# A graph network with expert layers: stages written out, and the last stage's data fetched and prepared in earlier stages

**Profiler page.** The page is one execution under the profiler, slowest core; times in us unless marked ns, Lnnn a source line. Parts: engine busy times, 40 slices in busy tenths (PEclk is TensorE's granted clock), DMA queues, the critical chain, the costliest instruction groups (busy, mean ns, idle before and its releaser), DMA issues. The chain is left out here.

```text
span 2803.8 us, 37672 instructions
## 1 busy us (share of the span) xinstructions
PE 2428.5 (87%) x10876; PEld 1881.2 (67%) x10876; DVE 1772.8 (63%) x4089; ACT 1139.5 (41%) x2071; POOL 670.9 (24%) x675
## 2 busy tenths in 40 slices
PE   5698829399999999999957999999966499999998
PEld 4465617277777777777745888888854377777776
DVE  7454287577777777777544555555556377777775
ACT  6453301344354453444343222222232565665651
POOL 5444300311121111211021221221221333333320
PEclk8799959699999999999978999999987699999999
DMA  4112001411211212211043334334352655656531
GB/s 134 46 31 52 11 4 70 156 61 50 87 69 67 90 56 80 89 50 57 31 157 105 130 128 132 129 126 133 118 160 90 171 132 132 163 129 165 135 105 46
DMA packets 156248, 271.68 MB, mean 97 GB/s; under 512 B 35618, under 2 KB 36258, under 8 KB 155878
## 3 DMA queue, kind: packets, MB, share of 16 engines
q1 hardware_dynamic: 122854, 202.74, 21.5%
q0 software_dynamic: 33280, 67.71, 10.8%
HBM read 186.35 MB, written 100.41 MB: 102 GB/s over the span
## 5 line engine op out<-in xcount | busy, mean ns | idle before, releaser
L1053 POOL TENSOR_TENSOR d_rs<-d_ve,net_half_neg 128x4 f32<-128x4 f32 x60 | 61.2, 1019 | 563.0 <-DVE d_ve L1109 471.0
L1931 ACT ACTIVATE conv_h<-conv_h 128x512 f32<-128x512 f32 x80 | 50.6, 632 | 310.4 <-DVE conv_h L1893 310.4
L2342 POOL DMA_INDIRECT d_own<-message,d_at x80 | 130.6, 1633 | 162.6 <-DMA d_own<-own 142.6
L1863 DVE TENSOR_TENSOR conv_yl<-conv_pty,conv_yh 128x512 fp32r<-128x512 f32 x80 | 55.4, 692 | 180.1 <-ACT conv_yh L1927 168.0
L1374 ACT ACTIVATE d_act_out<-d_pa 128x512 f32<-128x512 f32 x80 | 46.7, 584 | 243.7 <-PE d_pa L67 243.7
L65 PE MATMUL d_po<-d_w_hi,d_hh 128*128 128x512 f32 x320 | 132.2, 413 | 14.0 <-DVE d_x L1200 14.0
L65 PE MATMUL conv_p<-conv_w_hi,conv_yh 128*128 128x512 f32 x320 | 133.8, 418 | 0.6 <-DVE conv_yl L1863 0.6
L65 PE MATMUL d_pa<-d_xh,d_w_hi 128*128 128x512 f32 x320 | 132.4, 414 | 0.5 <-DVE d_w_lo L1126 0.5
L1066 POOL DMA_INDIRECT d_val<-values,d_at x80 | 87.8, 1098 | 185.7 <-DVE d_x L1187 165.6
L65 PE MATMUL d_pc<-d_xh,d_w_hi 128*128 128x512 f32 x320 | 131.6, 411 | 0.0
L66 PE MATMUL d_pa<-d_xl,d_w_hi 128*128 128x512 f32 x320 | 128.9, 403 | 0.0
(11 more groups left out here) (513 smaller groups left out, 7213.3 us busy)
## 6 DMA issues: line engine op xcount, KB each, us to landing
d_x<-in_x SPq DMA_DIRECT2D x20, 1024.0 KB, 7.2
y<-d_y SPq DMA_DIRECT2D x80, 256.0 KB, 2.0
conv_yin<-y SPq DMA_DIRECT2D x80, 256.0 KB, 2.7
h<-conv_h SPq DMA_DIRECT2D x80, 256.0 KB, 2.0
own<-conv_own SPq DMA_DIRECT2D x80, 256.0 KB, 2.0
d_own<-own SPq DMA_DIRECT2D x80, 256.0 KB, 4.1
d_x<-y SPq DMA_DIRECT2D x80, 256.0 KB, 2.8
out<-d_res SPq DMA_DIRECT2D x80, 256.0 KB, 2.5
```

What stands on the lines that cost most here:

```text
L1053: pool.tensor_tensor(rs[n][:], ve[n][:], k.half_neg[:, 0:T], ALU.pow).then_inc(pow_done[n], 1)
L1863: v.tensor_tensor(lo[:, t % 2, :], bank[t % 2][:], hi[:, t % 2, :].bitcast(F32), ALU.subtract)\
L1931: act_.activation(h[:, t, :], h[:, t, :], ACT.Relu).then_inc(h_made, 1)
L2342: pool.indirect_dma_start(own[n][:, t, :], None, k.message2[:, :], bass.IndirectOffsetOnAxis(ap=at[:, t:t + 1], axis=0), bounds_check=EP + ...
```

**Timings so far.**

| | us |
|---|---|
| time, median of 3 runs (2800.49 to 2804.03) | 2803.28 |
| the profiled execution: its own time | 2806.13 |
| its span | 2803.8 |
| TensorE matmul busy (87% of the span) | 2428.5 |
| VectorE busy (63%) | 1772.8 |
| ScalarE busy (41%) | 1139.5 |
| GpSimd busy (24%) | 670.9 |

**Computes.**

```python
x = x + gnn0(layernorm(x), (src, dst), edge_attr_8, ...)   # attention over 2500 edges
x = x + ffn0(layernorm(x), ...)                            # 16 experts, top 2 of 4 groups, top 2 in each
x = x + gnn1(layernorm(x), ...)
x = x + ffn1(layernorm(x), ...)

def graph_conv(x, W0, W1, b, diag, edge_vals, edge_src, edge_dst):   # twice in gnn1
    self_term = diag[:, None] * (x @ W0)
    msgs = edge_vals[:, None] * (x @ W1)[edge_src]
    neigh = segment_sum(msgs, edge_dst, num_segments=n)
    return relu(self_term + neigh + b)

def ffn1(x):                                               # 8 experts, hidden 32
    gate_vals, idx = top_k(x @ router_w, 2)
    gates = softmax(gate_vals)
    for e in range(8):
        h = relu(x @ w1[e] + b1[e]) @ w2[e] + b2[e]
        y = layernorm(x + h) * gamma[e] + beta[e]
        w = sum(where(idx == e, gates, 0.0), axis=-1)
        out = out + w[:, None] * y
    return out
```

**Change tried.** The loops of both expert stages and of both message stages are written out. In the first expert stage VectorE's steps are put in another order: the first two row statistics of the residual rows are taken a group earlier, and two of the four residual additions stand earlier in the routing chain. The message stages gather with the index column in place instead of a copy of it, tile by tile. The arithmetic for the last stage's expert weights is cut into 16 steps that stand in groups 1 to 4 of the convolution, and into further steps that stand between the tiles of the second messages, with their TensorE part. Its inputs are loaded during the first messages, together with the convolution's first rows, biases and diagonal. The second convolution's weight is loaded and split during the convolution. The last stage's own terms of groups 0 and 1 and its rows of groups 0 to 2 are loaded during the second messages. The diff, cut to its core:

```diff
--- before.py
+++ after.py
@@ -982,11 +982,7 @@
 
         def bodies(eng, body):
 
-            body(0, 0)
-            with eng.Fori(0, (NG - XS) // XS) as i:
-                for c_ in range(1, XS + 1):
-                    body(i, c_)
-            for c_ in range(NG - XS + 1, NG):
+            for c_ in range(NG):
                 body(0, c_)
 
...
                 g = i * XS + c_
                 v.wait_ge(x1_made, 4 * g + 4 + 4)
                 if in_range(i, c_, -1):
                     v.wait_ge(x1_normed, 4 * g)
                 hold(v)
-                statistics(v, g, c_ % XS, 1)
+                for t in range(2):
+                    v.bn_stats(st[1][:, t, :], x[c_ % XS][:, t, :])
+
+            def front1(i, c_):
+                statistics(v, i * XS + c_, c_ % XS, 1, 2)
 
             def front1_end(g):
                 v.wait_ge(pow_done[1], g + 1)
...
                 chunk(g, 1)
+                if mid:
+                    low(g + 1, n1, 2)
                 if behind:
                     back_variance(i, c_ - 1)
                 if front:
                     front0_end(g + 2)
-                if mid:
...
+                scale_up(g, 2)
                 if mid:
                     low(g + 1, n1, 3)
+                scale_gate(g, 2)
                 low_hidden(g, 2)
                 scale_up(g, 3)
                 if front:
                     for t in range(T):
                         add(g + 2, u2, t)
+                    front1_begin(i, c_ + 2)
                 scale_gate(g, 3)
                 low_hidden(g, 3)
                 if mid:
-                    routing(g + 1, {10: lambda: back(g, u, 0), 18: lambda: back(g, u, 1)})
+                    routing(g + 1, {6: lambda: back(g, u, 0), 10: lambda: back(g, u, 1)})
...
         def _(pool):
-            with pool.Fori(0, EG) as g:
-                pool.wait_ge(scaled, 4 * g + 4)
+            for n in range(ET):
+                t = n % T
+                pool.wait_ge(turned, n + 1)
                 hold(pool)
-                pool.tensor_copy(at[:], k.rec["d"][:, ds(T * g, T), 0]).then_inc(at_made, 1)
-                pool.tensor_copy(weights[:], k.rec["d"][:, ds(T * g, T), 2].bitcast(F32)).then_inc(at_made, 1)
-                pool.wait_ge(at_made, 2 * g + 2)
-                for t in range(T):
-                    pool.wait_ge(turned, 4 * g + t + 1)
-                    hold(pool)
-                    pool.indirect_dma_start(rows[:, t, :], None, source[:, :],
-                                            bass.IndirectOffsetOnAxis(ap=at[:, t:t + 1], axis=0),
-                                            bounds_check=NPAD - 1, oob_is_err=False).then_inc(rows_in[t], 16)
-            if beside:
-                beside.constants(pool)
+                pool.indirect_dma_start(rows[:, t, :], None, source[:, :],
+                                        bass.IndirectOffsetOnAxis(ap=k.rec["d"][:, n, 0:1], axis=0),
...
             scale(0, 3)
             body(0, True, False)
-            with act_.Fori(1, EG - 1) as g:
-                body(g, False, False)
-            for n in range(1, len(jobs)):
-                split_high(n)
-            body(EG - 1, False, True)
+            for g in range(1, EG):
+                body(g, False, g == EG - 1)
+                if jobs and g in (1, 3):
+                    split_high((g + 1) // 2)
 
         @block.vector
...
-            for n in range(1, len(jobs)):
-                split_low(n)
-            v.wait_ge(weight_low, len(jobs))
-            if beside:
-                beside.arithmetic(v)
+                    beside.arithmetic(v, T * g + t)
+                    if jobs and T * g + t in (8, 16):
+                        split_low((T * g + t) // 8)
+            if jobs:
+                v.wait_ge(weight_low, len(jobs))
...
             turn(0, 1)
-            pe.wait_ge(weight_low, 1)
-            with pe.Fori(0, EG - 1) as g:
-                body(g, False)
-            body(EG - 1, True)
-            if beside:
-                beside.products(pe)
+            if jobs:
+                pe.wait_ge(weight_low, 1)
+            for g in range(EG):
+                body(g, g == EG - 1)
 
         @block.sync
...
-            for n, (source_, _, _) in enumerate(jobs):
-                sp.dma_start(stage[n][:], source_).then_inc(loaded[n], 16)
-            if beside:
-                beside.loads(sp)
-            with sp.Fori(0, EG) as g:
+            for n, (source_, _, _, _) in enumerate(jobs[0:2]):
+                sp.dma_start(jobs[n][1][:], source_).then_inc(loaded[n], 16)
+            beside.loads(sp)
+            if jobs:
+                sp.wait_ge(weight_low, 1)
+                beside.late_loads(sp)
+            for g in range(EG):
                 for t in range(T):
                     sp.wait_ge(row_out, 4 * g + t + 3)
                     sp.dma_start(table[ds(g * GR + t * P, P), :], out[:, t % 2, :]).then_inc(stored[t % 2], 16)
+                    beside.prefetch(sp, T * g + t)
+                    if jobs and T * g + t == 9:
+                        sp.wait_ge(weight_low, 2)
+                        sp.dma_start(jobs[2][1][:], jobs[2][0]).then_inc(loaded[2], 16)
             for n in range(2):
                 sp.wait_ge(stored[n], 16 + 16 * ET // 2)
             if empty_rows:
...
+        diag = c.sb("diag", [P, NT])
+        bias = [c.sb(f"bias{n}", [P, D]) for n in range(2)]
+        consts, w12_in, w12_high, w12_low = (c.sem(n) for n in ("consts", "w12_in", "w12_high", "w12_low"))
+        y_in = [c.sem(f"y_in{t}") for t in range(T)]
+
+        def first_loads(sp):
+            prep.loads(sp)
+            sp.dma_start(diag[:], a["diag"]).then_inc(consts, 16)
+            for n in range(2):
+                sp.dma_start(bias[n][:], a[f"g_b{n + 1}"].broadcast_to([P, D])).then_inc(consts, 16)
+
+        def load_rows(sp):
+            for t in range(T):
+                sp.dma_start(yin[:, t, :], k.y[t * P:t * P + P, :]).then_inc(y_in[t], 16)
+
+        beside = Beside()
+        beside.loads, beside.late_loads, beside.zeros, beside.constants = first_loads, load_rows, prep.zeros, prep.constants
+        with ExitStack() as inner:
+            stage = Core(nc, inner, "stage").sb("stage", [P, KC, D])
+            messages(nc, k, "msg1", k.y, w11, [(chunks(a["g_w11"]), yin, *w11), (chunks(a["g_w01"]), stage, *w["w01"]),
+                                               (chunks(a["g_w02"]), stage, *w["w02"])], k.message1, beside)
         msg = c.sb("msg", [P, T, D])
...
+
+            for g in range(5):
+                group(g)
+            sp.wait_ge(prep.chain, prep.GR_SPLIT)
+            for n in range(2):
+                sp.dma_start(w12_stage[n], chunks(a["g_w12"])[:, 2 * n:2 * n + 2, :]).then_inc(w12_in, 16)
+            with sp.Fori(5, NG - 1) as g:
+                group(g)
             for t in range(T):
...
             low(v, 0, 0, pty, yh, yl, yl_made, yh_made)
             group(0, first=True)
-            with v.Fori(1, NG - 1) as g:
+            for g in range(1, 5):
+                group(g, beside=True)
+            with v.Fori(5, NG - 1) as g:
                 group(g)
+            for n in range(2):
+                half = slice(2 * n, 2 * n + 2)
+                v.wait_ge(w12_high, n + 1)
+                v.tensor_tensor(w11[1][:, half, :], w12_stage[n], w11[0][:, half, :].bitcast(F32), ALU.subtract)\
+                 .then_inc(w12_low, 1)
             group(NG - 1, last=True)
...
                     step(g, t)
+            act_.wait_ge(w12_in, 32)
+            for n in range(2):
+                act_.activation(w11[0][:, 2 * n:2 * n + 2, :], w12_stage[n], ACT.Copy).then_inc(w12_high, 1)
             for t in range(T):
...
+    def arithmetic(v, n):
+
+        if n == 0:
+            s.eng = v
+            v.wait_ge(consts, 17)
+            for t in (x.route, x.expert):
+                s(v.memset(t[:].bitcast(F32), 0.0))
+            s(v.tensor_copy(x.fold[:], k.ident[0:WIDE, 0:SMALL]))
+            s.settle()
+            s(v.tensor_tensor(x.fold[:, 0:LOGITS], x.fold[:, 0:LOGITS], k.ident[0:WIDE, SMALL:WIDE], ALU.add))
+            s(v.tensor_copy(x.expert[:, :, LOGITS:SMALL], ex[:]))
+            s(v.tensor_tensor(x.spread[:], sp1[:], sp2[:], ALU.add))
+            s(v.tensor_scalar(is_hi[:], is_lo[:], -1.0, 1.0, ALU.mult, ALU.add))
+        elif n == 1:
+            v.wait_ge(arrived, 16 * 20)
+            s.link(v.tensor_copy(x.w1[0][:], w1[:]))
+        elif n == 2:
+            s(v.tensor_tensor(x.w1[1][:], w1[:], x.w1[0][:].bitcast(F32), ALU.subtract))
...
+    def turned_weights(v, n):
+
+        pt, pg, psq = programs.banks
+        if n in (3, 5, 7, 9):
+            kc = (n - 3) // 2
             v.wait_ge(turned, kc + 1)
             s(v.tensor_scalar(w2t[:, kc, :], pt[:, 0:FC1 * P], 2.0, None, ALU.mult))
             s.link(v.tensor_scalar(route[:, kc, 8:16], pt[:, FC1 * P:FC1 * P + 8], 2.0 / D, None, ALU.mult))
-        s(v.tensor_copy(x.w2t[0][:], w2t[:]))
...
```

(197 more changed lines are left out.)

68 lines of the change are left out of this document (18 added, 50 removed).

**Outcome.** The edit saved 2.7% of the run time.

The changed kernel took 2729.22 us, median of 4 runs (2727.9 to 2729.76), against 2803.66 us before (median of 4): a ratio of 0.9728, 95% interval 0.9705 to 0.9752. The profiled span fell from 2803.8 to 2726.2 us.

What follows compares the result with a forecast made beforehand. TensorE was taken to bound the kernel inside its stages, but mostly to stand still where the change acts. Terms 24 + 10 + 6 + 7 + 27 + 10 - 10 = 74 us saved gave 2729 us, between 2702 and 2758.

Steps and rivals of the forecast that it cites:

- Expert arithmetic: After the last message product: arithmetic spread over convolution and messages lets the stage close in 4 us, saving 28 - 4 = 24 us.
- First rows of the last stage loaded ahead: Start of the last stage: with 5 MB of first rows already fetched, about 10 of the remaining 35 us go.
- The stretch in front of the convolution: The convolution's first transposes wait 10.8 us for rows that are now there; about 6 us saved.
- the one in front of the second messages: Second message stage: its weight split, with a scan behind it, leaves the path; with the lighter queue about 7 us saved.
- Loops of the expert stages: Both expert stages: a turn costs about 3 us idle and 1.8 us low clock; six turns written out save about 27 us.
- Other order of VectorE's steps: First expert stage: residual adds and statistics moved forward get back perhaps 10 of 14.0 us in and around waits for d_x.
- Costs inside the convolution and the messages: VectorE and TensorE steps now inside these chains, and weight splits before the last group, lose about 10 us.
- The strongest way to a slower time: Both expert stages: instruction-fetch stalls, about 2.5 us in each of 40 groups, lose 100 us, giving about 2830 us; slower 0.02.

**Why the prediction was right, and where single steps were off.**

The kernel came out at 2729.2 us where 2729 was forecast. That the change is faster, and by about 75 us, was reasoned; that the two figures meet within 1 us is luck. Three terms of the sum were off and cancelled: by traces and runs the terms are 24.7 + 5.9 + 7.0 + 8.0 + 37.9 + 0.8 - 9.3 = 75.0 us, against 24 + 10 + 6 + 7 + 27 + 10 - 10 = 74 in the forecast.

- **The main cause** is that TensorE no longer stands still at places where it waited for something other than its own work. Three parts carry it. The largest is the loops of the two expert stages: with them put back the two stages took 38.4 us more and the kernel 2770.8 instead of 2729.2 us. The second is the arithmetic for the last stage's expert weights, which stood behind the second messages: put back there, the stretch from the last message product to the last stage's first transposes took 29.2 us more and the kernel 2752.7 us. The third is the two shorter stretches at the ends of the convolution, 7.0 and 8.0 us by the traces before and after; no run undid them alone.
- **Expert arithmetic, 24 us forecast.** From the end of the last message product to the last stage's program 28.8 us passed before and 4.1 us after: 24.7 us saved. The step was right, down to the estimate of 4 us for the stage's closing.
- **First rows of the last stage loaded ahead, 10 us forecast.** This term was mis-sized. With the loads back in the last stage's own program the time from the last message product to the first transposes was 38.7 instead of 32.6 us: the term was 6.1 us. The forecast worked the 10 out of no row. The traces show where the 6 us lie: GpSimd starts the first gather 3.5 us after the stage's program begins before the change and 1.1 us after it, and from there to ScalarE's first step on the gathered rows it takes 8.2 and 6.3 us. The rest of the stretch stayed, as eight gathers, four for each of the first two groups, still run before the first transposes, and GpSimd takes as long for one as before, 1633 and 1615 ns. The page's two groups, before and after:

```profile
L2342 POOL DMA_INDIRECT d_own<-message,d_at x80 | 130.6, 1633 | 162.6 <-DMA d_own<-own 142.6
```

```profile
L2431 POOL DMA_INDIRECT next_own<-message,d_at x80 | 129.2, 1615 | 168.9 <-DMA next_own<-own 136.7
```

- **The stretch in front of the convolution, 6 us forecast, and the one in front of the second messages, 7 us forecast:** 7.0 and 8.0 us measured between the same TensorE instructions. The waits agree with the reasons given: TensorE's wait of 10.8 us for the convolution's first rows is gone, with one of 3.9 us on its own sequencer in that place, and the first scan of the second messages no longer stands behind a weight split on VectorE.
- **Loops of the expert stages, 27 us forecast:** too low. The forecast took about 3 us of idle and 1.8 us of low clock for each of six turns, which makes 28.8 and not 27. For the turns that was about right: in the kernel before, the periods with a turn and the ones behind them are together 26.5 us longer than their neighbours. What it left out is that a looped program also lengthens the periods between the turns, 42.2 us in the first expert stage against 41.7 written out. With all loops back the two stages took 38.4 us more; between the kernels before and after, the first stage lost 22.2 us and the last 16.5. And the forecast did not ask whose turn it is: with the loops in VectorE's program alone 34.3 of the 38.4 us were back. VectorE's waits of the kernel before show it, where neither TensorE nor ScalarE has a wait of that kind ("issue": the engine waits for nothing that the profile shows):

```profile
DVE d_terms L2628 <- issue: 9.4, 3, 3.4
DVE d_less_mean L1210 <- issue: 7.8, 3, 2.8
```

  There are three turns in each stage, with 2.5 to 3.4 us each in which nothing is waited for. The Trainium skill, in "Runtime: NRT & Kernel Launch", section "Instruction fetch mechanics", says that a taken branch to code outside the small instruction window stalls the engine until the page is fetched. On VectorE the trace agrees: in each of these six idle stretches a packet of 8 KB of an instruction queue starts, 0.4 to 1.3 us after the idle began. No run took the fetch away, so it is not shown that it accounts for the whole idle, nor why the turns of ScalarE and TensorE in the same loops show none. The cause of the longer periods between the turns is open too; a candidate is that VectorE's sequencer carries out some 720 register instructions between 560 and 1250 us when its program is looped, and none when it is written out.
- **Other order of VectorE's steps, 10 us forecast:** this step failed. With the old order back and the programs written out, the stage took 852.5 us, within the 851.7 to 853.1 us of kernels that have the new one, and the kernel 2730.0 instead of 2729.2 us. The wait for the residual rows (d_x) in front of the down product, 14.0 us before, fell to 0.4, and a wait of 9.9 us of the logits' transposes for ScalarE's copy took its place. In the steady periods the order moved the wait and did not shorten the chain: they are 41.7 us with either order. With the loops in place the new order does count a little: a kernel with the loops of before and the new order had a first expert stage of 869.4 us, against 873.9 before. So 0.8 to 4.6 of the stage's 22.2 us can be put down to the order, depending on which change is counted first.
- **Costs inside the convolution and the messages, 10 us forecast:** 5.9 + 2.2 + 1.2 = 9.3 us in the net, but from other parts, so that this figure is luck. The arithmetic cost 8.0 us there, as measured by taking it out. Another 10.0 us were not in the forecast: the first stores of the first messages stood behind some 45 load issues in one queue, and with the loads spread that stage took 70.3 instead of 80.3 us and the kernel 2721.6 us. What paid for it was not in the forecast either: without arithmetic the second message stage took 65.4 us against 70.6 before, and without the queued loads the first took 70.3 against 74.4, so about 9 us came from the message stages' own new form. Which part of it, the gathers tile by tile, the earlier weight splits or the loops written out, was not tried apart.
- **The strongest way to a slower time,** straight programs that stall on fetching instructions in every group of the expert stages, did not occur: written out, the last stage's steady periods are 27.6 us, against 27.7 to 28.1 in the groups away from the turns before, and VectorE has no idle of kind "issue" above 0.3 us in either stage. In the convolution, where its program is written out for the first groups and the arithmetic stands, it has three that it did not have before, 4.5 us together.

**What to carry to other kernels.**

A turn of a hardware loop on an engine that feeds the bottleneck within the same group is not free: look for idle of kind "issue" in that engine's waits, at the period of the loop, and count the periods between the turns too, before the gain is put down to a new order of steps. When a wait of the bottleneck disappears, compare the stage's length and the list of all its waits before crediting the change; here one wait of 14 us was exchanged for another of 10. Loads moved ahead should not be queued in front of a stage's first stores: here, with the same loads issued between the stores, the stage took 10 us less.

**What was not expected of the hardware.**

The turn of a loop left 2.0 to 3.9 us of idle on VectorE, over the three kernels with loops in its program, and none of that kind on TensorE or ScalarE, also where all engines turned. The loops put back in VectorE's program alone cost the last stage as much (21.4 us) as the loops of all engines (20.7 us). An indirect gather of the last stage took 1.6 us on GpSimd and one of the messages or of the convolution 1.0 to 1.2 us, before and after. They are not the same operation: the gather of the last stage adds the fetched rows to those that lie in the buffer (`compute_op=ALU.add`), the others write plainly. No run tried one gather in both forms.
